# Order of nine loads in a two-sequence decoder layer: the row copy of x and the inverse tables moved forward

## What was changed

The same nine loads go into the same queue in another order. The row copy of x (256 KB) goes ahead of the context (256 KB) and the key weights (768 KB), the inverse tables (512 KB) go ahead of the value weights (768 KB), and these are the last of the nine. All else is as it was.

```diff
             load("eye", EYE[:], eye)
+            load("xN", ROWSB[:], xN)
             load("ctx", CTX[:], ctxT)
             load("wk", WK, wkT)
+            load("inv", IT[:], inv)
             load("wv", WV, wvT)
-            load("inv", IT[:], inv)
-            load("xN", ROWSB[:], xN)
```

## The program it belongs to

```python
x = _layernorm(x + _L0_attn_ref(x))            # autocorrelation by FFT, the top 6 lags, softmax, weighted sum of rolled rows
x = _layernorm(x + _L0_xattn_ref(x, ctx, Wq, Wk, Wv, Wo))   # 16 query heads, 4 key/value heads of 96, keys from ctx and x
x = _layernorm(x + _L0_ffn_ref(x, w1q, a1, b1, w3q, a3, b3, w2q, a2, b2))   # silu gate, low-rank additions
```

## The kernel as it stood

| what | value |
|---|---|
| time, median of 3 runs | 85.33 us (82.45, 85.33, 88.43) |
| the profiled execution: span of core 5, the slowest | 83.9 us (its own time is not listed apart from the three) |
| spans of the other seven cores | 78.4 to 80.4 us |
| busy on core 5: PE, DVE, ACT, POOL | 69.7, 49.9, 48.5, 37.5 us |
| chain that ended last, core 5 | PE 34%, DVE 25%, DMA 19% (all of it ROWSB<-in_xN), ACT 8% |
| granted TensorE clock of core 5, 20 to 24 and 24 to 28 us | 0.71, 0.50 |
| granted TensorE clock of the other cores, 12 to 36 us | 1.00 |
| GB/s of core 5, 12 to 16 and 16 to 20 us | 329, 129 |

### Its profile

How to read it: one execution, slowest core, us unless ns; L and a number is a source line. 1 busy time by engine, 2 the same in 40 slices (tenths; PEclk the granted TensorE clock), 3 DMA queues, 4 the chain that set the end, 5 groups by cost and what they waited for, 6 DMA issues and landing times.

```text
span 83.9 us, 1333 instructions; the slowest of 8 cores (78.4 to 83.9 us)
## 1 busy us (share of the span) xinstructions
PE 69.7 (83%) x457; PEld 59.8 (71%) x457; DVE 49.9 (59%) x146; ACT 48.5 (58%) x116; POOL 37.5 (45%) x20
## 2 busy tenths in 40 slices
PE   4943999993099899999998999999999999999200
PEld 1232989590088599999895996978997799998000
DVE  1030039710948559432434899899996781999970
ACT  1501075703995495398999779999000678679010
POOL 7600000000044523999999794599991000890000
PEclk9999579999655799999999999999999999999998
DMA  0988999989999999999999976000000000000003
GB/s 11 230 231 226 289 335 302 305 103 202 416 387 286 278 337 275 328 359 317 341 284 317 228 266 244 2 0 0 0 8 0 0 0 0 0 0 0 0 0 125
DMA packets 4029, 14.75 MB, mean 176 GB/s; under 512 B 428, under 2 KB 1580, under 8 KB 3756
## 3 DMA queue, kind: packets, MB, share of 16 engines
q1 hardware_dynamic: 3464, 14.22, 56.5%
q10 hardware_dynamic: 560, 0.46, 2.1%
HBM read 14.42 MB, written 0.26 MB: 175 GB/s over the span
## 4 chain that ended last, share of the span: by engine, by line
PE 34%; DVE 25%; DMA 19%; ACT 8%; issue 5%; SPq 4%; DVEq 0%
DMA ROWSB<-in_xN 19%; PE bank L226 10%; PE bank L427 5%; PE bank L286 4%; SPq L172 4%; DVE OTL L829 4%; PE bank L308 3%; DVE PT L804 2%; DVE OTH L820 2%; DVE OTL L827 2%; ACT bank L570 2%; PE bank L249 2%; ACT WOH L552 2%; DVE PX L797 2%; PE bank L331 2%
## 5 line engine op out<-in xcount | busy, mean ns | idle before, releaser
L652 POOL TENSOR_TENSOR WOL<-WO,WOH 128x1536 fp32r<-128x1536 f32 x4 | 13.8, 3452 | 2.7 <-ACT WOH L552 2.4
L637 POOL TENSOR_TENSOR WKVR<-WKV,WVH 128x768 fp32r<-128x768 f32 x1 | 1.8, 1812 | 20.7 <-DVE PR L749 20.7
L487 ACT ACT_TABLE_LOAD x6 | 7.7, 1283 | 1.8 <-issue 1.8
L226 PE MATMUL bank<-XT,WQ 128*128 128x128 f32 x72 | 8.5, 275 | 0.0
L226 PEld LDWEIGHTS bank<-XT,WQ 128*128 128x128 f32 x72 | 8.3, 192 | 0.0
L664 POOL TENSOR_TENSOR PA<-Hb,A 128x344 f32<-128x344 f32 x3 | 3.6, 1226 | 8.5 <-DVE Hb L892 8.5
L286 PE MATMUL bank<-IT,PR 128*128 128x128 f32 (+1 forms) x12 | 3.8, 503 | 3.4 <-DVE PR L749 3.4
L656 POOL TENSOR_TENSOR W13L<-W,WKVR 128x688 fp32r<-128x688 f32 (+1 forms) x2 | 6.3, 3148 | 0.1
L331 PE MATMUL bank<-WOH,OTH 128*128 128x256 f32 x24 | 6.3, 298 | 0.0
L286 PEld LDWEIGHTS bank<-IT,PR 128*128 128x128 f32 x12 | 3.1, 331 | 4.4 <-issue 4.0
L647 POOL TENSOR_TENSOR BS<-B,BS 32x2752 fp32r<-32x2752 f32 x1 | 6.1, 6053 | 0.1
(11 more groups left out here) (172 smaller groups left out, 182.9 us busy)
## 6 DMA issues: line engine op xcount, KB each, us to landing
WQ<-in_wqT SPq DMA_DIRECT2D x4, 768.0 KB, 18.3
WO<-in_woT SPq DMA_DIRECT2D x4, 768.0 KB, 26.1
W<-in_w SPq DMA_DIRECT2D x1, 1376.0 KB, 29.7
A<-in_a SPq DMA_DIRECT2D x1, 1376.0 KB, 10.9
WKV<-in_wkT SPq DMA_DIRECT2D x1, 768.0 KB, 8.7
WKV<-in_wvT SPq DMA_DIRECT2D x1, 768.0 KB, 10.7
W<-in_w2T SPq DMA_DIRECT2D x1, 768.0 KB, 27.3
IT<-in_inv SPq DMA_DIRECT2D x1, 512.0 KB, 13.7
```

What stands on the lines that cost most here:

```text
L226: ins = pe.matmul(dst[:, m * P:(m + 1) * P], wts[:, k, m * P:(m + 1) * P], act[:, k, :], start=i == 0, stop=i == KD - 1)
L487: act.activation(junk[:, n, :], epsb[:], func)
L652: pool.tensor_tensor(WOL[:, v], WO[:, v], WOH[:, v].bitcast(F32), ALU.subtract).then_inc(wo_lo, 1)
```

## Forecast, written ahead of the run

The prediction took a late wv at line 233 to hold up the chain to the inverse transform, about 2.1 us later after absorbed idling. Net 1.5 to 2.1 us more on 85.33 gave 87.1 us, range 84.4 to 89.5.

## Measured

Slower: a run takes 2.2% more time than it did.

The changed kernel took 84.85 us (median of 4 runs, 84.65 to 85.07). The kernel before took 84.63 us over its four runs, but these spread from 82.45 to 88.43. The ratio of the two is 1.022 with a 95% interval of 1.012 to 1.032: slower, by about 2%; whether by more or by less than 2% the interval leaves open. In some executions of any kernel here one die is disturbed, with a lower clock and a longer time; those are left out of every ratio, and where too few others were left a kernel has medians only.

The account below looks back on a forecast made before the run.

Parts of the forecast that it names:

- The wait for xN goes: Ahead of the inverse transform: TensorE's idling for xN, 3.44 us on core 5 and 0.79 on core 0, is removed.
- The last of the nine is now wv and lands when xN did: At line 233: wv lands at 17.8 us (core 0) and 20.2 (core 5), starting the line 2.9 and 5.5 us later.
- The key weights land about 1 us later, hidden behind the wait for wv: Ahead of line 233: key weights land about a microsecond later, costing nothing because TensorE waits for wv anyway.
- The transform 2.1 us later, about 0.6 us of it absorbed by a wait for output weights: Line 286 on core 0: about 2.1 us later; behind it only some 0.6 us of waiting can absorb a part.
- The late core is 2.1 us later too: Line 286 on core 5: 5.5 us later at line 233, less 3.44 us of idling absorbed, about 2.1 us later.
- strongest counter-case: Core 5: wv passes the transfer dip, lands near 17 us; about 82.8 us in all. Faster by over 2%: 0.17.
- 87.1 us, slower: Whole kernel: 1.5 to 2.1 us more on 85.33; slower by over 2% had chance 0.55.

## Afterwards

### Why the change costs about 2%, and where the prediction held

The main cause: line 233, the first half of the context's values, starts 3.3 us later in the middle core (15.0 to 18.3 us), and it stands ahead of the turn (the transposition) of the lag weights in TensorE's program, and so ahead of all that leads to the inverse transform (line 286). Two limits set its start, and they nearly tie. The value weights (wv), now last of nine loads, land at 17.7 us instead of 14.6. And the key matmuls end near 18.1 us instead of 15.2, since their weights land 1 us later and they then run at half clock, 4.5 us instead of 2.9. Less the 0.7 us or so that TensorE used to idle for the row copy of x (xN) ahead of the inverse transform, the transform is 2.7 us later (20.6 to 23.4), and the middle core's span is 2.6 us longer. With six matmuls on zeros put ahead of the wait for the key weights, the ratio to before was 1.026 (1.017 to 1.035) and the transform came back by 0.8 us; with the wait for the value weights taken away (the key weights multiplied in their place), 1.030 (1.021 to 1.040) and 1.4 us; the changed kernel has 1.022. With both, the transform was back to within 0.2 us of before and the profiled execution took 82.57 us, where before took 82.96 on the same chip. Three other executions of that kernel took 84.6 to 87.7 us, so the proof of the tie is in the traces and not in the time of the slowest core.

How near the tie is can be estimated from the changed kernel's own trace. Take for each core the start and the end of its keys and the landing of wv, and let line 233 start at the later of the two limits; that gives 18.3 us in the middle core, as measured. With keys of 2.92 us it would have been 17.8, with no wait for wv 18.0, with both 16.0, and the kernel with both edits measured 15.9. So in this trace either limit alone is worth 0.3 to 0.5 us and the two together 2.3. What the single edits gained beyond that (0.8 and 1.4 us) is in part that the key weights landed 0.4 us sooner in their traces.

Point by point:

- *The wait for xN goes.* Right. xN now lands near 9.4 us instead of 17.8, and nothing waits for it.
- *The last of the nine is now wv and lands when xN did, 17.8 us on a usual core; line 233 starts then.* The landing was right: 17.7 us in the middle core, and 18.2 on core 0, the core that the sum was made for, where 17.8 was taken. But line 233 started when wv landed on two cores only. Moving the inverse tables alone opened a gap of up to 1.1 us ahead of line 233, so the mechanism is real. The nine landed in the order of issue in every trace here. The Trainium skill, page "DMA: Bandwidth & Descriptors", section "Queues, rings and completion order", says that each DMA engine takes the descriptors of one ring in order, though completions of a queue need not come in order; by that rule, the order seen here is not promised.
- *The key weights land about 1 us later, hidden behind the wait for wv.* This is the step that failed. The landing was right (12.0 to 13.1 us), but not that it is hidden. The sum took the 2.9 us of the kernel before for the key matmuls. They took 4.4 to 5.5 us on all eight cores, ended after wv had landed on six, and only two cores ever waited for wv (0.57 and 1.49 us). Moving the row copy alone, with the value weights early, gave a ratio of 1.027 (1.007 to 1.047) by this alone, where the prediction had only a microsecond to hide.
- *Why the keys were slow.* On core 3 of the changed kernel TensorE idled 3.27 us for the key weights, and the granted clock was 0.50 (1.2 GHz) from 13 to 16 us. Before, the idle time ahead of the keys was 0.2 to 1.2 us and the keys took 2.92 us on six of eight cores (3.45 and 3.76 on the others). Six matmuls on zeros ahead of the wait gave the keys their 2.9 us back on six of eight cores, and on all eight in the kernel that also took the wait for wv away; without them the changed kernel had such keys on none of eight cores, and run again on one. The Trainium skill, page "TensorE: Matmul & The Clock Gate", section "HAM oscillation — how this bites in real kernels", says that a wait for a DMA between two blocks of matmuls can put the array back to the half rate, so that the block behind the wait starts slow; the trace of core 3 agrees, with 0.50 behind 3.27 us of idle time. Rows of before could have priced it: the inverse transform (line 286) took 3.75 us at a granted clock of 0.50 on the late core and 2.26 at full clock on the others, and by that ratio 2.92 becomes 4.8 (an estimate). From 13.1 us the keys would then end near 17.9, beside 17.8 for wv.
- *The transform 2.1 us later, about 0.6 us of it absorbed by a wait for output weights.* Mis-sized: 2.7 us later on core 0, since line 233 started at 18.4 us behind the keys and not at 17.8, and the span of the same core grew by 2.6 (79.5 to 82.1), so hardly anything was absorbed. Core 0 also didn't stand for all seven usual cores, as was taken: the idle time ahead of the transform was 0.02 to 1.95 us on them, 0.72 in the middle core.
- *The late core is 2.1 us later too.* Wrong on that core (core 5). It was late in one execution, when xN landed at 20.2 us. After the change no core of the profiled execution was that late: wv landed on the same core at 17.1 us, and the core's span went from 83.9 to 81.1 us. A spread that came with one execution was taken as if it went with the core. The prediction's strongest counter-case was this: wv lands near 17 us on the late core too, which then loses its 3.4 us stall, and the kernel takes about 82.8 us (its own terms, 3.4 and 1.5 less 2.1, give 82.5). The landing came out so, the time did not, since the seven other cores were 1.8 to 4.1 us longer. Whether wv rather than xN in that place helps against such a late landing was not tested.
- *87.1 us, slower.* The direction and the size (1.8 us on 85.33; 2.2% measured) held, in part by luck: the key time left out did not add, as it tied with a wait that was in the sum, and the late core that was to set the time was not late again. The absolute time came out 2.3 us lower, mostly, it seems, because 85.33 was the middle of three scattered runs; the kernel before took 82.96 and 83.53 us, median of seven runs each, beside the experiments.

What stays open: how much of the half-clock time is due to the idle time ahead of the keys and how much to waits before it. With the row copy alone forward the core that idled 0.55 us there had keys of 4.77 us, and a core that idled 1.32 us had 2.92; with the zeros in place one core idled 2.23 us and had 4.54, another 2.34 us and had 2.92. So the idle time just ahead does not tell the speed. Open too is why the middle core was 80.05 to 80.7 us without the wait for wv in three executions, for 81.4 to 82.15 in four of the changed kernel, where the changed kernel's trace puts that wait at 0.3 us.

### What to carry to other kernels

When a load is put ahead of others in one queue, go down the list of all that it delays, and for each ask not only when the consumer starts but what TensorE does meanwhile: idle time in front of a block of matmuls can cost a second time, in their clock. Where two late limits meet at one instruction, taking away one may show nothing in the time of the slowest core (1.026 and 1.030 here, for 1.022 with both in place); the trace of the kernel with both taken away shows what they were worth together, and the span of the middle core shows more than that of the slowest. It may also pay to put the consumer of the last load behind, not ahead of, the critical step in the program of its engine; a kernel with the right output that does so was not run here.

### What the runs showed of the hardware

On cores 4 and 5 of the changed kernel the 24 key matmuls took 4.5 us although the record has a granted clock of 1.00 from 12 to 19 us. The rows of the context tile have the durations of single matmuls (ns, min/median/max, then first and last start). On core 5:

```profile
L226 PE MATMUL bank<-CTX,WKV x24: 274/421/553, 13.0 to 17.2; 128*128 128x128 f32 x24
```

and on core 3, whose clock is recorded as 0.50:

```profile
L226 PE MATMUL bank<-CTX,WKV x24: 275/421/552, 13.1 to 17.2; 128*128 128x128 f32 x24
```

So a recorded clock of 1.00 does not prove the full clock; the durations of equal matmuls do better. The same holds in the kernel with the row copy alone (cores 2 and 5, keys of 4.77 and 4.54 us at a recorded 1.00), and in the kernel before (cores 3 and 6, 3.45 and 3.76 us). Besides this, the rate of the loads dipped between 16 and 20 us on most cores of both kernels: on core 5 from 329 GB/s to 129 before, and to 205 after, with the DMA engines as busy as ever (share 1.07 and 1.01). What causes the dip was not tried.
